# A reciprocal square root in 8 VectorE instructions instead of 9, and one more wait for GpSimd, in a fused delta-rule attention and feed-forward block

**Trace summary.** How to read it: one execution, slowest core, us unless ns; L and a number is a source line. 1 busy time by engine, 2 the same in 40 slices (tenths; PEclk the granted TensorE clock), 3 DMA queues, 4 the chain that set the end, 5 groups by cost and what they waited for, 6 DMA issues and landing times. The chain is left out here.

```text
span 601.3 us, 9044 instructions
## 1 busy us (share of the span) xinstructions
PE 490.0 (81%) x2153; PEld 307.2 (51%) x2153; DVE 540.8 (90%) x1448; ACT 413.0 (69%) x1282; POOL 445.4 (74%) x319
## 2 busy tenths in 40 slices
PE   3554458899898989898989898989989679789882
PEld 1111344465656565555556464646565555547551
DVE  3599999999999999999999999999999999987666
ACT  4662344658588797888788888887787728374473
POOL 1007777877989898989898998989898869766430
PEclk9776678989899999999999999999999989899995
DMA  5766053543526161716253545444352602020012
GB/s 139 153 121 143 0 91 98 89 101 67 122 53 137 34 140 52 155 38 132 73 102 107 94 113 93 115 80 110 65 125 47 142 0 71 1 71 22 15 35 54
DMA packets 205717, 51.08 MB, mean 85 GB/s; under 512 B 163168, under 2 KB 205408, under 8 KB 205664
## 3 DMA queue, kind: packets, MB, share of 16 engines
q1 hardware_dynamic: 205088, 50.24, 39.1%
q10 hardware_dynamic: 576, 0.26, 0.2%
HBM read 27.93 MB, written 22.54 MB: 84 GB/s over the span
## 5 line engine op out<-in xcount | busy, mean ns | idle before, releaser
L1484 DVE TENSOR_TENSOR states<-states,outer_bank 128x128 f32<-128x128 f32 x512 | 145.4, 284 | 11.5
L303 POOL TENSOR_TENSOR qs_prod<-states,qn_rows 128x2048 f32<-128x2048 f32 (+1 forms) x32 | 145.8, 4557 | 8.0 <-DVE states L1484 7.6
L520 PE MATMUL ps_p<-qs_prod,ident 128*128 128x256 f32 x496 | 121.1, 400 | 25.7 <-POOL qs_prod L303 24.5
L520 PEld LDWEIGHTS ps_p<-qs_prod,ident 128*128 128x128 f32 x496 | 98.0, 200 | 58.8 <-POOL qs_prod L303 36.6
L1473 DVE TENSOR_REDUCE scan_bank<-ws_prod 128x64 f32<-128x576 f32 x128 | 97.1, 759 | 3.2
L1468 DVE TENSOR_TENSOR ws_prod<-scan_bank,states 128x512 f32<-128x512 f32 x128 | 88.4, 691 | 4.9
L1475 DVE TENSOR_TENSOR outer_bank<-scan_bank,kb_rows 128x512 f32<-128x512 f32 x128 | 89.1, 696 | 2.4
L691 PE MATMUL ps_z<-wd,act 128*128 128x128 f32 x448 | 56.4, 287 | 5.6 <-DVE act L1444 5.6
L354 POOL TENSOR_TENSOR wu_rows<-wu_rows,solve_tmp 128x768 f32<-128x768 f32 (+2 forms) x45 | 57.2, 1272 | 3.5
L691 PEld LDWEIGHTS ps_z<-wd,act 128*128 128x128 f32 x448 | 54.5, 202 | 6.1 <-DVE act L1444 6.0
L319 POOL TENSOR_TENSOR wu_rows<-raw,rs 128x512 f32<-128x512 f32 x15 | 21.8, 1452 | 46.5 <-DVE nmean_rs L1377 29.1
(11 more groups left out here) (213 smaller groups left out, 1141.1 us busy)
## 6 DMA issues: line engine op xcount, KB each, us to landing
d_qkv<-qkvT SPq DMA_DIRECT2D x48, 256.0 KB, 4.6
raw<-d_qkv SPq DMA_DIRECT2D x32, 384.0 KB, 4.0
xr<-in_L_attn_hidden_states SPq DMA_DIRECT2D x64, 64.0 KB, 2.1
d_o<-o_lane SPq DMA_DIRECT2D x16, 256.0 KB, 2.2
oT<-d_o SPq DMA_DIRECT2D x16, 256.0 KB, 3.4
xa<-in_L_attn_hidden_states SPq DMA_DIRECT2D x62, 64.0 KB, 2.8
out<-yout SPq DMA_DIRECT2D x60, 64.0 KB, 2.2
d_stat<-ssT SPq DMA_DIRECT2D x32, 32.0 KB, 1.9
```

The source lines that it names most:

```text
L303: return tensor_tensor(qs_prod[half][:, :, cols].rearrange("p k (t s v) -> p t s v k", s=SL, v=DK), states[:, t0:t0 + count].rearrange("p ...
L520: last = mm(ps_o, ident[:], qs_prod[half][:, k, :], start=(k == 0), stop=(k == DK - 1))
L1484: V.tensor_tensor(states[:, t0 + i, :], states[:, (t0 + i - 1) % T, :], outer[:, i, :], ALU.subtract).then_inc(scan_ok, 1)
```

**Starting point.**

| what | before |
|---|---|
| median of 3 runs | 605.15 us (603.05 to 605.18) |
| the profiled execution's own time | 603.05 us |
| its span | 601.3 us |
| DVE (VectorE) busy | 540.8 us, 90% |
| PE (TensorE) busy | 490.0 us, 81% |
| POOL (GpSimd) busy | 445.4 us, 74% |
| ACT (ScalarE) busy | 413.0 us, 69% |

**Reference program.**

```python
def rmsnorm(x, w):
    return x * jax.lax.rsqrt(jnp.mean(x * x, axis=-1, keepdims=True) + 1e-6) * w
def l2norm(x):
    return x * jax.lax.rsqrt(jnp.sum(x * x, axis=-1, keepdims=True) + 1e-6)
def step(Sm, inp):                       # the delta rule, one token
    qi, ki, vi, bi = inp
    Sk = jnp.einsum('bhkv,bhk->bhv', Sm, ki)
    upd = ki[..., :, None] * (vi - Sk)[..., None, :]
    Sm = Sm + bi[..., None, None] * upd
    oi = jnp.einsum('bhkv,bhk->bhv', Sm, qi)
    return (Sm, oi)
def attn(hidden_states):                 # 16 x 512 tokens x 128, 16 heads of 8
    x = rmsnorm(hidden_states, ln1)
    q = l2norm(silu(x @ Wq)); k = l2norm(silu(x @ Wk)); v = silu(x @ Wv)
    beta = sigmoid(x @ Wb)
    o = delta_rule(q, k, v, beta)
    h = hidden_states + o @ Wo
    y = rmsnorm(h, ln2)
    return h + silu(y @ Wg) * (y @ Wu) @ Wd
def ffn(x):
    x_q = jnp.clip(x / input_scale, -448, 448).astype(float8_e4m3fn)
    return x_q * input_scale @ (weight_fp8 * weight_scale).T + bias
x = layernorm(x + attn(x))
x = layernorm(x + ffn(x))
```

**Patch.** The starting value y0 = seed is refined by one third-order step, with t = x0*y0*y0: y0 <- y0*(1.875 + 0.375*t*(t - 10/3)), five instructions with a second scratch tile, and then by one Newton step, three instructions. That is 8 dependent instructions in place of 9 for every root, in the loop and ahead of and behind it; in the loop the list of slots loses its last one, slot 15. And GpSimd's product for the first half of a segment's read-out, but for the last segment, waits until VectorE has done the exponents instruction of the same iteration.

```diff
--- before.py
+++ after.py
@@ -37,11 +37,11 @@
 ROUND = 2.0 ** 20
 HALF_MORE = 0x00400000
 RSQRT_SEED = float(0x5F3759DF)
-RSQRT_STEPS = ("x", "xyy", "y") * 3
-
-
-
-NORM_SLOTS = (1, 2, 3, 4, 5, 7, 9, 10, 12, 13, 14, 15)
+RSQRT_STEPS = ("x", "xy", "quadratic", "quadratic_y", "cubic", "x", "xyy", "y")
+
+
+
+NORM_SLOTS = (1, 2, 3, 4, 5, 7, 9, 10, 12, 13, 14)
 EXPONENT_SLOT = 45
 QUANT_OPS = 4
 MOMENTS = ("z13", "r11", "r12", "z14", "z15", "r13", "r14", "r15")
@@ -113,7 +113,7 @@
         head_sum = sb("head_sum", [P, 2 * H])
 
 
-        sumsq, rs = sb("sumsq", [P, COLS]), sb("rs", [P, COLS])
+        sumsq, rs, cubic = sb("sumsq", [P, COLS]), sb("rs", [P, COLS]), sb("cubic", [P, COLS])
         last_stats, last_moments_of = sb("last_stats", [P, 8, J, 6]), sb("last_moments", [P, 8, J, 2])
         last_rs, last_shift = sb("last_rs", [P, 8, J]), sb("last_shift", [P, 8, J])
         mean, nmean_rs = sb("mean", [P, 2 * J]), sb("nmean_rs", [P, 2 * J])
@@ -1282,6 +1282,8 @@
                 if has(1):
                     solve(pool, tt, s + 1, 1 - par)
                 if has(0):
+                    if s < LAST:
+                        wait(pool, exp_ok, s - 2)
                     read_out(s, par, 0)
 
             def last_segments(a, b, c, d):
@@ -1341,10 +1343,18 @@
 
             dve.wait_ge(init_ok, 3)
 
-            def rsqrt_step(step, x0, y0, t):
+            def rsqrt_step(step, x0, y0, t, u):
 
                 if step == "x":
                     return V.tensor_tensor(t, x0, y0, ALU.mult)
+                if step == "xy":
+                    return V.tensor_tensor(t, t, y0, ALU.mult)
+                if step == "quadratic":
+                    return V.scalar_tensor_tensor(out=u, in0=t, scalar=-10.0 / 3.0, in1=y0, op0=ALU.add, op1=ALU.mult)
+                if step == "quadratic_y":
+                    return V.scalar_tensor_tensor(out=t, in0=t, scalar=0.375, in1=u, op0=ALU.mult, op1=ALU.mult)
+                if step == "cubic":
+                    return V.scalar_tensor_tensor(out=y0, in0=y0, scalar=1.875, in1=t, op0=ALU.mult, op1=ALU.add)
                 if step == "xyy":
                     return V.scalar_tensor_tensor(out=t, in0=t, scalar=-0.5, in1=y0, op0=ALU.mult, op1=ALU.mult)
                 return V.scalar_tensor_tensor(out=y0, in0=t, scalar=1.5, in1=y0, op0=ALU.add, op1=ALU.mult)
@@ -1371,7 +1381,7 @@
                     V.tensor_scalar(y0.bitcast(I32), x0.bitcast(I32), -0.5, RSQRT_SEED, ALU.mult,
                                     ALU.add).then_inc(norm_ok, 1)
                 elif step in RSQRT_STEPS:
-                    rsqrt_step(step, x0, y0, t).then_inc(norm_ok, 1)
+                    rsqrt_step(step, x0, y0, t, cubic[:, lo:hi]).then_inc(norm_ok, 1)
                 else:
                     c0 = max(lo, COL_Z)
                     V.scalar_tensor_tensor(out=nmean_rs[:, c0 - COL_Z:hi - COL_Z], in0=mean[:, c0 - COL_Z:hi - COL_Z],
@@ -1432,7 +1442,7 @@
                 V.tensor_scalar(y0.bitcast(I32), x0.bitcast(I32), -0.5, RSQRT_SEED, ALU.mult, ALU.add).then_inc(last_ok, 1)
                 for i, step in enumerate(RSQRT_STEPS):
                     dve.wait_ge(last_ok, base + 2 + i)
-                    rsqrt_step(step, x0, y0, t).then_inc(last_ok, 1)
+                    rsqrt_step(step, x0, y0, t, cubic[:, cols]).then_inc(last_ok, 1)
                 dve.wait_ge(last_ok, base + LAST_STEPS - 1)
                 V.scalar_tensor_tensor(out=shift, in0=mean_var[:, :, 0], scalar=-1.0, in1=y0, op0=ALU.mult,
                                        op1=ALU.mult).then_inc(last_ok, 1)
```

**After the run.** The edit saved 1.0% of the run time.

| what | before | after |
|---|---|---|
| median | 605.05 us (603.05 to 605.18, 5 runs) | 599.04 us (597.55 to 599.32, 5 runs) |
| ratio after / before | | 0.9896, 95% interval 0.9875 to 0.9917 |
| the profiled execution: own time / span | 603.05 / 601.3 us | 599.32 / 597.6 us |
| DVE busy | 540.8 us | 534.8 us |
| POOL busy | 445.4 us | 443.6 us |

The change made the kernel faster by 6.0 us, 1.0%; 597.0 us was forecast.

What follows compares the result with a forecast made beforehand. VectorE was taken to set the loop's pace, busy nine tenths or more without gaps. Savings of 3.3 + 0.7 + 4.2 = 8.2 us from the 605.15 us median gave 597.0 us, range 593.5 to 601.5.

Steps and rivals of the forecast that it cites:

- the wait would cost GpSimd nothing that counts: Ahead of GpSimd's read-out product: the microsecond won returns as idle time, so GpSimd should be no later than before.
- held to slot 45: GpSimd's first half ends after VectorE wants to overwrite states; iterations lose more than they save, about 611 us; slower 0.03.
- the stall: VectorE's exponents starting behind GpSimd's read-out product took 4.69 us, once in the profiled execution; the wait removes 4.2 us.
- the price of a root instruction in the loop: One 144-column VectorE instruction fewer per iteration saves 0.21 us, its distance to the next start; about 3.3 us over sixteen.
- what the end of the loop gives back: Late in the loop, VectorE may wait for TensorE or ScalarE, giving back a microsecond or two.
- the ends: Roots ahead of the loop and those behind it that end the kernel, each one instruction shorter: estimated 0.7 us saved.
- the root's loop term: In the loop, one root instruction fewer in each of sixteen iterations: about 3.3 us saved.
- its term: The wait's part of the sum: VectorE's one standstill behind GpSimd's read-out product goes, 4.2 us saved.

**Why the prediction was right, and where its sum was off.**

**The main cause: an order race that the new wait ends.** GpSimd's read-out product (4.5 us) and VectorE's exponents instruction (0.42 us) do not run together; whichever starts second stands still until the first is done. Before the change the exponents led by 0.13 us, but in iteration 13 they came 0.23 us late and lost, and VectorE stood still for 4.2 us; this was so in both traces of the kernel before. With the wait put in alone the kernel took 600.3 us instead of 605.1 us, ratio 0.9931 (0.9907 to 0.9956): 4.8 us of the change's 6.0 us. With the short root alone, without the wait, it took 642.2 us, since GpSimd then started first in all twelve iterations and the exponents lasted 4.2 to 4.6 us in each. The Trainium skill, page "SBUF — State Buffer", section "Who interferes with whom", says that a VectorE instruction in a mode that uses both of its SBUF ports, and a GpSimd instruction, take a shared pair of ports as an exclusive lock, so that the second to start is blocked for the whole of the first. The traces agree: 4.15 to 4.59 us behind a product of 4.5 us, and 0.42 us when first. The Trainium skill, page "VectorE: DVE Perf Modes", section "The perf-mode tier table (the rule you actually need)", gives fp32 `tensor_scalar` from SBUF to SBUF twice the rate of `tensor_tensor`; here the exponents, a `tensor_scalar` on int32, take 0.42 us for 512 columns and the outer product 0.69 us for 512. No run tried the exponents in another form, so the runs show the standstill and its order, and that the ports are its reason rests on the page.

**Right: the wait would cost GpSimd nothing that counts.** It was argued that the microsecond that GpSimd wins ahead of its rows becomes idle time ahead of the product. In the middle of the loop GpSimd waits 0.4 us there, starts 0.50 us behind the exponents' start, and no iteration is longer for it. That held to slot 45 it would be late for the states, at about 611 us, did not come: with the wait alone an iteration took 31.80 us as before.

**Right in kind: the stall.** 4.2 us were forecast, one stall of 4.69 us that would become 0.45 us. The stall went, and the wait alone brought 4.8 us by the medians, with an interval of 2.7 to 5.6 us; the traced executions differ by 2.7 and 4.3 us. So the runs bear the size out no more closely than that.

**The step that failed: the price of a root instruction in the loop.** The forecast held that VectorE's instructions follow each other without gaps, so that one that goes is time that goes, and took the 0.21 us from the start of a root instruction to the start of its successor, 3.3 us in sixteen iterations. But the root's instructions stand between others of which the second needs the first, and that one starts late anyway: a root instruction begins 0.19 us behind a state update of 0.28 us, the next update, with nothing between, only 0.32 us behind it. What stands there costs only what it adds to that distance: two state updates start 0.41 us apart with a root instruction between them and 0.32 us without, product and sum 0.81 and 0.73 us. The price is 0.09 us and not 0.21 us, about 1.5 us in sixteen iterations. The iteration became 0.13 us shorter (31.80 to 31.67 us): 0.09 us in the stretch in which the root ends, and most of the rest because the exponents take 0.42 us instead of 0.45 us when they start 0.10 us and not 0.17 us ahead of the end of GpSimd's solve. In two traces of kernels with the short root where they still take 0.45 us the iteration is 31.70 us. `nmean_rs`, an instruction of 8 columns behind the root, costs nothing before or after: the outer product starts 0.79 us after the sum with it between them and 0.80 us without, and the sum starts 0.71 us after the product with it and 0.73 us without.

**Foreseen in kind, left out of the sum: what the end of the loop gives back.** The forecast allowed a microsecond or two where TensorE or ScalarE becomes what VectorE waits for, and put nothing of it into the 597.0 us. In the two traces of the changed kernel all that the root had gained in the loop went so. In iterations 14 and 15 TensorE waits 3.9 us for GpSimd's product, and the sum behind that wait runs in part at the 1.2 GHz level (granted clock 0.55 to 0.72), 5.1 to 6.6 instead of 3.7 us. So ScalarE began VectorE's first gate of iteration 15, the last iteration of the loop, at 532.70 us with the long root and the wait, and at 532.52 and 532.77 us in two traces with the short root: no difference. What the root gained lies behind that gate: from VectorE's use of it to the end it was 65.3 us with the long root, and 64.5 us in both traces with the short one, 0.8 us, where 0.7 us was estimated for the ends. Both traces are of the slowest execution of their group of runs (599.32 and 599.59 us); by the medians the short root is worth 1.3 and 2.0 us more than the wait alone, so other executions may have kept some of the loop's gain, of which no trace tells. With three extra matrix products on TensorE ahead of each of those two sums they took 3.72 us, VectorE took the gate 3.9 us earlier without waiting, and the kernel took 595.7 us, ratio to before 0.9879 (0.9847 to 0.9910), where the changed kernel has 0.9896 and 0.9902; those intervals overlap.

**Not foreseen, and open in part.** Early in the loop, in iterations 3 to 6, the changed kernel took up to 3.0 us more than three times 31.67 us. The loss was 3.0 us where TensorE's sums of iterations 3 and 4 were both slow, 1.5 us where one was, and 0.6 us in the two traces of kernels with extra matrix products, where neither was. Of it 1.4, 1.1 and 0.5 us are exponents instructions that began beside an instruction of GpSimd's solve and took up to 0.91 us: the race that the wait ends at the product stays open at the solve. Two extra matrix products placed ahead of the sum of iteration 2 came too early to act on it, so that the clock's part is read from four traces and not shown by an edit. Nor is a part of the short root ruled out, since the three traces with the long root have no such loss. For the end time it counts little: with the loop 2.3 us earlier at iteration 14, VectorE's gate of iteration 15 came only 0.5 us earlier.

The sum: 4.8 us from the wait and 0.8 us from the root behind the loop make 5.6 of 6.0 us measured; 8.2 us were forecast. The difference is the root's loop term of 3.3 us, of which 1.8 us were never there and the traces lost the other 1.5 us again. That the forecast missed by only 2.0 us owes something to the wait, which by the medians brought 0.6 us more than its term.

**What to carry to other kernels.**

Where two engines must not overlap and the order is a matter of a tenth of a microsecond, look at the start distance in every iteration: a single late issue costs the whole length of the longer instruction (4.2 us here), and a semaphore that fixes the order cost nothing here (31.80 us an iteration with it and without). It fixes the order against one instruction only: look at what else runs beside it. Before shortening a chain that stands in the gaps of another one, take the distance of two neighbours with one of its instructions between them and without; the difference is its price, not its duration and not the distance to its successor. And what is won in a loop counts only as far as the last engine that hands something over follows: find that hand-over and compare its absolute time in both traces.

**What the runs showed of the hardware.**

- A VectorE instruction of 144 columns, listed with 0.30 us and followed after 0.21 us, costs 0.09 us when it stands between two others of which the second needs the first: state updates 0.41 us apart with it and 0.32 us without, product and sum 0.81 and 0.73 us. One of 8 columns costs nothing there (0.79 and 0.80 us, 0.71 and 0.73 us).
- A GpSimd instruction of 0.73 us holds the exponents up as the product of 4.5 us does: started 0.15 us behind it, they took 0.85 us instead of 0.42 us.
- One issue delay at a fixed place: VectorE's exponents instruction of iteration 13 started 0.43 us after its predecessor's start instead of 0.20 us, in three traces of three of the kernels with the long root (the kernel before twice, the one with the wait alone), and in none of the kernels with the short one. All five of those show one gap of 0.14 us instead of 0.04 us ahead of a product in iteration 9, at 347 to 350 us (at 373.7 us in the kernel of 642 us). The cause is open.
- A later start of a sum was made up for within it: the sum of iteration 14 began at 479.21, 479.35 and 480.41 us in three traces (the changed kernel's second, that with the wait alone, the changed kernel's first), took 6.62, 6.48 and 5.41 us at a granted clock of 0.55, 0.57 and 0.68, and ended at 485.8 us in each. In a fourth, with two extra products in iteration 2, it began at 478.17 us, took 5.4 us and ended at 483.6 us, so this is no rule.
- Waits of 1.3 to 1.6 us ahead of a sum left it at the 2.4 GHz level (3.7 us, granted clock 1.00). A wait of 2.19 us was once followed by a sum of 5.4 us, and one of 3.30 us once by a sum of 3.72 us, so the length of the wait alone does not tell.
